# A two-layer attention and expert kernel: new instruction orders, the first unit's row maxima in PSUM, GpSimd's subtractions in halves

### What does this kernel compute?

```python
x = x + _L0_xattn_ref(_layernorm(x), ctx, ctx, gamma)   # 8 heads of 8 rows each, softmax over L = 256
x = x + _L0_ffn_ref(_layernorm(x), ...)                  # shared expert + 16 routed experts, top 4
x = x + _L1_xattn_ref(_layernorm(x), ctx, ctx, ...)      # 8 heads over the last axis, scores 64 x 64
x = x + _L1_ffn_ref(_layernorm(x), w1, w2, w3)           # rmsnorm, 8-bit activations, ternary weights
# first attention, of x and ctx as (64, 64, 256), h = 8 heads of 8 rows each:
qk = jnp.einsum('bhdq,bhdl->bhql', qh, kh) / sqrt(8)
ret = gamma * jnp.einsum('bhql,bhdl->bhdq', softmax(qk), vh)
# experts: silu(x @ wg.T) * (x @ wu.T) @ wd.T, weighted by `combine`, summed over all 16, plus the shared one
```

### What was edited?

All five lists are reordered (no step but W is added or left out; the lists of ScalarE, VectorE and TensorE are cut here). On TensorE there were 24 W steps of unit 0 and 14 of unit 3; there are now 31 and 6. On the DMA queue the projections (0I1) now stand ahead of the first two weight groups (0L0 256 KB, 0L1 512 KB), and the 2176 KB load of the down weights (0L9) stands behind all the other expert weights and the last block's. Unit 0's row maxima (mneg, 128x32) go to 32 columns of OD. Each GpSimd subtraction is two of half the columns.

```diff
@@ -48,49 +48,48 @@
 RING = True
 ORDER = {
     "SP": """
-    0N0 0N1 1N1 2N0 0L2 1N0 0L0 0L1 0I1 0L3 2N1 0L9 0L4 3N0 0L6 0L5 0L7 0L8 2A2 2A3 0I0 3N1 2P0 0L10 0L11 1M0
-    3A2 2M0 3A3 1G0 3P0 2G0 3M0 3G0 0D25 1D25 2D25 3D25
+    0N0 0N1 2N0 2N1 1N1 0L2 1N0 0I1 0L0 0L1 0L3 0L4 0L5 0L6 0I0 0L8 3N0 0L7 2A2 2A3 2P0 0L10 0L11 1M0 0L9 3N1
+    3A2 2M0 1G0 3A3 3P0 2G0 3M0 3G0 0D25 1D25 2D25 3D25
     """,
     "POOL": """
-    0I0 0A0 0I1 0I2 1A0 0I3 2A0 0U0 0U1 0U2 0U3 0U4 0U5 0U6 0U7 0U8 3A0 0R0 0C0 1R0 2R0 0D2 1C0 0D17 3R0 2C0 1D2
-    2D2 1D17 3C0 2D17 3D2 3D17
+    0I0 0A0 0I1 0I2 0I3 1A0 0U0 0U1 0U2 0U3 0U4 2A0 0U5 0U6 0U7 0U8 3A0 0R0 1R0 0C0 0D2 2R0 1C0 3R0 2C0 1D2 0D17
+    2D2 3C0 1D17 2D17 3D2 3D17
     """,
     "ACT": """
-    0A2 0A3 0K0 0O0 1A2 0U0 0U1 1A3 0U2 1P0 0C2 1P1 0U3 1C2 2A2 1K0 1P2 0U4 0X0 0X1 2A3 0X2 0X3 0U5 0X4 0X5 0X6
-    0U6 0X7 0U7 0G0 0U8 3A2 2K0 0R2 0R3 0Q0 0E0 0Q1 0E1 1X0 1X1 0T0 0T1 1X2 1X3 0E2 1X4 1X5 0E3 0T2 0Q3 0T3 0E4
-    0T4 3A3 0E5 0E6 1X6 0T5 1X7 2X0 1G0 2X1 0T6 0E7 2X2 0E8 2X3 0T7 0T8 2X4 2X5 2X6 2X7 0C3 1R2 1R3 2G0 0C5 1E0
...
-    3D16 3D28 3D24
+    0A2 0A3 0K0 1A2 0O0 1P0 0U0 0C2 1A3 0U1 1P1 0U2 1C2 0U3 0U4 2A2 1P2 1K0 0U5 0U6 0X0 0X1 0X2 0X3 2A3 0X4 0X5
+    0X6 0X7 0U7 0G0 0U8 2K0 0R2 0R3 0Q0 0Q1 0E0 0E1 1X0 1X1 0T0 0T1 1X2 1X3 0E2 1X4 1X5 0E3 0T2 0Q3 0E4 0Q4 3A3
+    0T3 0T4 3A2 1X6 0E5 1X7 0E6 1G0 0T5 0T6 2X0 2X1 0E7 0E8 2X2 2X3 0T7 0T8 2X4 2X5 2X6 2X7 0C3 1R2 1R3 2G0 0C5
...
+    2D24 3D24
     "DVE": """
-    0A0 0I1 0A1 0A2 0I0 0A3 0I4 0O1 1A0 1A2 0I3 0I5 1A1 0H0 1A3 0H1 2A0 0H2 0H3 0H4 0H5 0H6 0H7 0I2 2A2 0M0 2A1
-    3A0 2A3 1H0 1H1 1H2 1H3 0F0 0Q0 0R0 1H4 1H5 0R1 1H6 1H7 0R2 1M0 0R4 2H0 2H1 3A2 0R5 0E0 0R6 0Y0 0E1 0Y1 0S0
-    0Q3 0E2 0Y2 0E3 2H2 2H3 0Y3 2H4 2H5 3A1 0E4 0Y4 2H6 2H7 0E5 3A3 0Y5 2M0 0E6 0Y6 0Q4 0Q5 0E7 0Y7 0E8 0Y8 1F0
...
-    3D15 3D16 3D17 3D28 3D18 3D19 3D20 3D21 3D22 3D26 3D23 3D27 2D25 3D25
+    0I0 0A0 0I1 0A1 0A3 0I4 0A2 0O1 0I5 1A2 1A0 0I3 1A1 0H0 0H1 1A3 0H2 0H3 2A0 0H4 0H5 0H6 0H7 0M0 2A1 0I2 2A3
+    3A0 2A2 1H0 1H1 1H2 1H3 0F0 0Q0 0R0 1H4 1H5 0R1 1H6 1H7 0R2 0R4 1M0 2H0 3A1 0R5 2H1 0E0 0R6 0E1 0Y0 0Y1 0S0
+    0Q3 0Q4 0E2 0Y2 2H2 2H3 0E3 0Y3 2H4 2H5 0E4 0Y4 2H6 2H7 3A2 3A3 2M0 0E5 0Y5 0E6 0Y6 0E7 0E8 0Y7 0Y8 1F0 1R0
...
+    3D16 1D25 3D17 3D28 3D18 3D19 3D20 3D23 3D21 3D26 3D22 3D27 2D23 2D25 3D25
     "PE": """
-    0K0 0W0 0W1 0O0 0O1 0H0 0C2 0H2 1C2 0H4 0H6 1K0 0W2 0W3 0W4 0W5 0M0 0W6 0X0 0W7 0W8 0W9 0W10 0X2 0V0 0X4 0V1
-    0X6 0W11 0V2 1H0 0V3 1H2 0W12 0G0 0W13 2K0 0W14 1H4 0W15 0W16 0W17 0W18 0W19 0W20 1H6 0W21 0R1 0R3 1M0 2H0
-    0E0 0E1 1X0 0T0 0W22 0W23 0S0 0T1 1X2 1V0 0E2 1X4 0E3 0T2 0Z0 2H2 0Z1 0E4 2H4 0T3 0Z2 0E5 2H6 0Z3 0T4 1V1
-    0E6 2M0 1V2 1X6 0T5 0Z4 0Z5 2X0 1V3 0T6 0E7 2X2 0E8 0T7 2V0 0Z6 2X4 0T8 0Z7 0Z8 2V1 2X6 2V2 0C3 1R1 0C4 1R3
-    2V3 3H0 1E0 1E1 0C6 2C2 1T0 0C7 1E2 1T1 1Z0 1E3 1T2 1Z1 3H2 1E4 1T3 3K0 1E5 0C10 1Z2 3H4 1T4 1Z3 1E6 2R1 1T5
-    1Z4 3H6 1E7 1T6 1Z5 1E8 2R3 3M0 1T7 1Z6 0D11 2E0 0D12 0D14 1T8 1Z7 2E1 3X0 2T0 1Z8 2E2 2T1 3X2 3V0 2E3 2T2
...
-    3W4 3W5 0D25 3C6 3C7 3C9 3C8 1D24 3W6 2D24 3W7 1D25 3W8 3D11 3D12 3D14 2D25 3W9 3W10 3W11 3W12 3W13 3D24
-    3D25
+    0W0 0W1 0W2 0W3 0W4 0W5 0K0 0O1 0W6 0O0 0W7 0C2 0H0 0W8 0W9 0W10 0W11 0W12 0H2 1C2 0H4 0W13 0W14 0W15 0W16
+    0H6 1K0 0W17 0W18 0W19 0W20 0W21 0M0 0W22 0X0 0W23 0W24 0W25 0W26 0X2 0V0 0X4 0V1 0X6 0V2 1H0 0W27 0V3 1H2
+    0G0 2K0 1H4 0W28 1H6 0R1 0R3 1M0 2H0 0E0 0E1 1X0 0W29 0T0 0S0 0T1 1X2 1V0 0E2 1X4 0E3 0W30 0T2 2H2 0Z0 0Z1
+    0E4 2H4 0Z2 0T3 1V1 2H6 0E5 0T4 0Z3 1X6 0E6 2M0 1V2 1V3 0Z4 0T5 0T6 2X0 0E7 0E8 2X2 2V0 0Z5 0Z6 0T7 2X4 0T8
+    0Z7 0Z8 2V1 2X6 2V2 0C3 1R1 0C4 1R3 2V3 3H0 1E0 1E1 0C6 2C2 1T0 0C7 1E2 1T1 1Z0 3H2 1E3 1Z1 1T2 1T3 1E4 1Z2
+    3H4 1Z3 1T4 1E5 0C10 1E6 3H6 1T5 1Z4 1E7 1T6 3K0 1Z5 1E8 2R1 1Z6 0D11 3M0 1T7 0D12 0D14 1T8 1Z7 2E0 2R3 2E1
...
+    2C4 3T4 3E5 3E6 2C6 3Z2 2C7 3T5 3T6 3Z3 2C10 3E7 1D11 3Z4 1D12 3E8 3Z5 3T7 1D14 3Z6 3T8 3Z7 3Z8 2D11 2D12
+    2D14 3C3 3C4 3C9 3C6 3W0 3C7 3C8 3W1 3W2 0D24 1D24 0D25 3W3 3D11 3D12 3D14 1D25 2D24 2D25 3W4 3W5 3D24 3D25
     """,
 }
 
@@ -565,8 +564,11 @@
             def split_weights(_, k):
                 n = group_at[k + 1] - group_at[k]
                 pool.wait_ge(split_h.sem, k + 1)
-                pool.tensor_tensor(wgu_l[:, group(k)], stage_at[k % 4][:, 0:n], wgu_h[:, group(k)].bitcast(F32),
-                                   ALU.subtract).then_inc(split_l.sem, 1)
+                for i in range(2):
+                    half = slice(i * n // 2, (i + 1) * n // 2)
+                    ins = pool.tensor_tensor(wgu_l[:, group(k)][:, half], stage_at[k % 4][:, half],
+                                             wgu_h[:, group(k)][:, half].bitcast(F32), ALU.subtract)
+                ins.then_inc(split_l.sem, 1)
 
             def router(u, k):
                 if k == 0:
@@ -857,13 +859,15 @@
                 if k == 0 and u > 0:
                     dve.wait_ge(mhl_ready.sem, mhl_ready.at(u - 1))
                 dve.wait_ge(s1_ready.sem, s1_ready.at(u, k))
-                dst = mneg[:, :, :].rearrange("p c (g s) -> p g c s", g=4)[:, g0:g0 + 2, :, s]
+
+                kept = OD[:, 0:32].rearrange("p (c h) -> p c h", c=2) if u == 0 else mneg
+                dst = kept[:, :, :].rearrange("p c (g s) -> p g c s", g=4)[:, g0:g0 + 2, :, s]
                 dve.tensor_reduce(dst, score_buffer(u, "H", k)[:, :, :].rearrange("p v (c l) -> p v c l", c=2),
                                   AX.X, ALU.max, negate=True).then_inc(s1_read.sem, 1)
                 if k == 7:
                     dve.wait_ge(s1_read.sem, s1_read.at(u, k))
                     if u == 0:
-                        maxima = mneg[:, :, :].rearrange("p c (g s) -> p c g s", g=4)
+                        maxima = kept.rearrange("p c (g s) -> p c g s", g=4)
                         high, low = (mhl_0[:, :, :, 4 * i:4 * i + 4] for i in range(2))
                     else:
                         if u > 1:
```

More of the change, by code:

```diff
@@ L57 @@
+    2D2 3C0 1D17 2D17 3D2 3D17
     """,
     "ACT": """
-    0A2 0A3 0K0 0O0 1A2 0U0 0U1 1A3 0U2 1P0 0C2 1P1 0U3 1C2 2A2 1K0 1P2 0U4 0X0 0X1 2A3 0X2 0X3 0U5 0X4 0X5 0X6
-    0U6 0X7 0U7 0G0 0U8 3A2 2K0 0R2 0R3 0Q0 0E0 0Q1 0E1 1X0 1X1 0T0 0T1 1X2 1X3 0E2 1X4 1X5 0E3 0T2 0Q3 0T3 0E4
-    0T4 3A3 0E5 0E6 1X6 0T5 1X7 2X0 1G0 2X1 0T6 0E7 2X2 0E8 2X3 0T7 0T8 2X4 2X5 2X6 2X7 0C3 1R2 1R3 2G0 0C5 1E0
-    0Q4 1E1 0C6 1T0 0Q5 1E2 1T1 2C2 1T2 1E3 1T3 1E4 3K0 1E5 1T4 1E6 2R2 1T5 1E7 1T6 2R3 1T7 1E8 0D11 0D12 2E0
@@ L63 @@
-    0D14 1T8 2E1 2T0 3X0 3X1 2T1 2E2 3X2 3X3 2T2 2E3 3X4 3X5 2E4 2T3 3X6 3X7 3G0 1C3 2T4 2E5 0D16 2E6 0D28 1C5
-    2T5 1C6 3C2 2T6 2E7 2E8 3R2 2T7 3R3 2T8 3E0 3E1 3T0 3T1 3E2 3E3 3T2 3T3 0D24 3E4 3E5 2C3 3T4 3E6 2C5 3T5 2C6
-    1D11 3E7 3T6 3E8 1D12 1D14 3T7 1D16 3T8 1D28 2D11 2D12 3C3 2D14 2D16 2D28 3C5 3C6 1D24 2D24 3D11 3D12 3D14
-    3D16 3D28 3D24
+    0A2 0A3 0K0 1A2 0O0 1P0 0U0 0C2 1A3 0U1 1P1 0U2 1C2 0U3 0U4 2A2 1P2 1K0 0U5 0U6 0X0 0X1 0X2 0X3 2A3 0X4 0X5
+    0X6 0X7 0U7 0G0 0U8 2K0 0R2 0R3 0Q0 0Q1 0E0 0E1 1X0 1X1 0T0 0T1 1X2 1X3 0E2 1X4 1X5 0E3 0T2 0Q3 0E4 0Q4 3A3
@@ new lines @@
+    0T3 0T4 3A2 1X6 0E5 1X7 0E6 1G0 0T5 0T6 2X0 2X1 0E7 0E8 2X2 2X3 0T7 0T8 2X4 2X5 2X6 2X7 0C3 1R2 1R3 2G0 0C5
+    1E0 1E1 0C6 1T0 2C2 1T1 1E2 1E3 1T2 1T3 1E4 1T4 1E5 1E6 1T5 1E7 1T6 0Q5 3K0 2R2 1E8 0D11 1T7 0D12 1T8 0D14
+    2E0 2R3 2E1 2T0 3X0 3X1 2E2 2T1 0D16 3X2 3X3 2E3 3X4 3X5 2T2 3X6 3X7 2T3 2E4 3G0 2E5 1C3 2T4 2T5 2E6 1C5 2E7
+    1C6 2T6 3C2 2E8 3R2 3R3 2T7 2T8 3E0 3E1 3T0 3E2 3T1 0D28 3T2 3E3 3E4 2C3 3T3 3T4 3E5 2C5 3E6 2C6 3T5 3T6 3E7
+    1D11 1D12 3E8 1D14 3T7 3T8 1D16 1D28 2D11 2D12 2D14 3C3 2D16 2D28 3C5 3C6 0D24 1D24 3D11 3D12 3D14 3D16 3D28
@@ L67 @@
+    2D24 3D24
     """,
     "DVE": """
-    0A0 0I1 0A1 0A2 0I0 0A3 0I4 0O1 1A0 1A2 0I3 0I5 1A1 0H0 1A3 0H1 2A0 0H2 0H3 0H4 0H5 0H6 0H7 0I2 2A2 0M0 2A1
-    3A0 2A3 1H0 1H1 1H2 1H3 0F0 0Q0 0R0 1H4 1H5 0R1 1H6 1H7 0R2 1M0 0R4 2H0 2H1 3A2 0R5 0E0 0R6 0Y0 0E1 0Y1 0S0
-    0Q3 0E2 0Y2 0E3 2H2 2H3 0Y3 2H4 2H5 3A1 0E4 0Y4 2H6 2H7 0E5 3A3 0Y5 2M0 0E6 0Y6 0Q4 0Q5 0E7 0Y7 0E8 0Y8 1F0
-    0J0 0C0 1R0 0C1 1R1 0C4 1R2 1R4 3H0 3H1 1E0 0C6 1Y0 1R5 1R6 1E1 1Y1 0C7 1E2 1Y2 2F0 1E3 1Y3 3H2 3H3 0C9 2R0
-    1E4 0C10 1Y4 1E5 2R1 3H4 1Y5 3H5 0D0 1E6 0D3 1Y6 3H6 3H7 1E7 0D4 1Y7 0D5 0D9 0D6 2R2 0D7 0D8 3M0 1E8 1Y8 2R4
@@ L74 @@
[L74 to L78, removed]
@@ L79 @@
-    3C6 2D20 2D21 2D26 3C7 2D22 2D27 3C10 3D0 3D3 3D4 3D5 3D6 3D7 1D23 3D8 3D9 1D25 2D23 3D10 3D12 3D13 3D14
-    3D15 3D16 3D17 3D28 3D18 3D19 3D20 3D21 3D22 3D26 3D23 3D27 2D25 3D25
+    0I0 0A0 0I1 0A1 0A3 0I4 0A2 0O1 0I5 1A2 1A0 0I3 1A1 0H0 0H1 1A3 0H2 0H3 2A0 0H4 0H5 0H6 0H7 0M0 2A1 0I2 2A3
+    3A0 2A2 1H0 1H1 1H2 1H3 0F0 0Q0 0R0 1H4 1H5 0R1 1H6 1H7 0R2 0R4 1M0 2H0 3A1 0R5 2H1 0E0 0R6 0E1 0Y0 0Y1 0S0
+    0Q3 0Q4 0E2 0Y2 2H2 2H3 0E3 0Y3 2H4 2H5 0E4 0Y4 2H6 2H7 3A2 3A3 2M0 0E5 0Y5 0E6 0Y6 0E7 0E8 0Y7 0Y8 1F0 1R0
@@ new lines @@
+    0J0 0C0 1R1 0C1 0Q5 0C4 1R2 1R4 3H0 3H1 1E0 1E1 1Y0 0C6 1R5 1R6 0C7 1Y1 2F0 1E2 1Y2 1E3 1Y3 3H2 3H3 1E4 0C9
```

(19 more changed lines are left out.)

### What does the profiler show before the change?

The page is one execution under the profiler, slowest core; times in us unless marked ns, Lnnn a source line. Parts: engine busy times, 40 slices in busy tenths (PEclk is TensorE's granted clock), DMA queues, the critical chain, the costliest instruction groups (busy, mean ns, idle before and its releaser), DMA issues.

```text
span 224.1 us, 3927 instructions; the slowest of 8 cores (220.3 to 224.1 us)
## 1 busy us (share of the span) xinstructions
PE 194.3 (87%) x1364; PEld 138.7 (62%) x1364; DVE 164.7 (73%) x450; ACT 111.2 (50%) x232; POOL 38.5 (17%) x43
## 2 busy tenths in 40 slices
PE   1867599997789999979989999999999999977754
PEld 0755475476556766646767777666867777845531
DVE  4697930369995996386899997624788779999773
ACT  3456458730688228665652345845542432542341
POOL 7427844670000000020000100000000010110100
PEclk9999755566799999999999999999999999999996
DMA  6999999469320002260100000001000000000001
GB/s 121 278 306 315 234 228 236 135 136 271 116 72 3 0 0 79 53 136 8 44 0 1 0 9 0 1 3 28 21 0 3 1 0 4 0 0 23 3 23 47
DMA packets 10139, 16.46 MB, mean 73 GB/s; under 512 B 2024, under 2 KB 7560, under 8 KB 9864
## 3 DMA queue, kind: packets, MB, share of 16 engines
q1 hardware_dynamic: 8856, 14.64, 23.8%
q10 hardware_dynamic: 1264, 1.57, 3.0%
HBM read 12.44 MB, written 2.88 MB: 68 GB/s over the span
## 4 chain that ended last, share of the span: by engine, by line
PE 49%; DVE 28%; issue 8%; DMA 5%; SPq 5%; ACT 3%; POOL 1%; POOLq 0%; ACTq 0%; DVEq 0%
PE GU L1281 14%; DVE mneg L861 9%; PE Y L1301 8%; PE OD L1232 7%; SPq L523 4%; DVE taken L893 3%; PE S L1208 3%; DMA proj<-in_w_proj 2%; PE GU L1289 2%; DVE work L954 2%; PE GU L1313 2%; DMA taken<-od_sb 2%; PE Y L1130 2%; PE S L1244 1%; DVE work L938 1%
## 5 line engine op out<-in xcount | busy, mean ns | idle before, releaser
L1281 PE MATMUL GU<-wgu_h,yT_split 128*128 128x512 f32 (+1 forms) x144 | 52.8, 416 | 0.3
L1301 PE MATMUL Y<-wd,work 128*128 128x256 f32 x136 | 35.1, 384 | 0.1
L861 DVE TENSOR_REDUCE mneg<-S 128x4 f32<-128x1024 f32 x27 | 32.2, 1219 | 2.0 <-PE S L1178 1.7
L644 ACT ACTIVATE E<-S 128x1024 f32<-128x1024 f32 x30 | 29.7, 1025 | 7.8 <-PE S L1208 4.8
L1281 PEld LDWEIGHTS GU<-wgu_h,yT_split 128*128 128x128 f32 x144 | 27.4, 194 | 9.7 <-issue 2.4
L1281 PE MATMUL GU<-wgu_l,yT_split 128*128 128x512 f32 (+1 forms) x72 | 28.0, 389 | 0.0
L1301 PEld LDWEIGHTS Y<-wd,work 128*128 128x128 f32 x136 | 23.9, 190 | 4.1 <-issue 0.8
L681 ACT ACTIVATE work<-GU 128x256 f32<-128x256 f32 (+1 forms) x36 | 13.4, 373 | 23.9 <-PE GU L1281 23.9
L938 DVE SCALAR_TENSOR_TENSOR work<-work,GU 128x256 f32<-128x256 f32 (+1 forms) x36 | 14.5, 402 | 12.6 <-ACT work L681 12.4
L690 ACT COPY work<-GU 128x256 f32<-128x256 f32 (+1 forms) x36 | 13.0, 361 | 21.5 <-PE GU L1289 21.2
L568 POOL TENSOR_TENSOR wgu_l<-late,wgu_h 128x1024 fp32r<-128x1024 f32 (+1 forms) x9 | 20.0, 2243 | 9.8 <-ACT wgu_h L604 9.7
(11 more groups left out here) (206 smaller groups left out, 328.5 us busy)
## 6 DMA issues: line engine op xcount, KB each, us to landing
late<-in_w_gu SPq DMA_DIRECT2D x8, 512.0 KB, 7.0
wd<-in_w_d SPq DMA_DIRECT2D x1, 2176.0 KB, 13.0
aug<-rows SPq DMA_DIRECT2D x8, 192.0 KB
late<-in_w SPq DMA_DIRECT2D x1, 1408.0 KB, 8.0
rows<-xs SPq DMA_DIRECT2D x4, 256.0 KB, 5.2
aug<-rows ACTq DMA_DIRECT2D x4, 192.0 KB
taken<-od_sb SPq DMA_DIRECT2D x24, 32.0 KB, 1.9
late<-in_w SPq DMA_DIRECT2D x1, 640.0 KB, 5.8
```

What stands on the lines that cost most here:

```text
L644: act.activation(E[m % 2][:, g0:g0 + 2, :, :].rearrange("p a b c -> p a (b c)"), score_buffer(u, "X", k)[:, :, :], ACT.Exp, scale=float(DH ...
L861: dve.tensor_reduce(dst, score_buffer(u, "H", k)[:, :, :].rearrange("p v (c l) -> p v c l", c=2), AX.X, ALU.max, negate=True).then_inc(s1_ ...
L1281: ins = pe.matmul(GU[m % 2][:, 0:width], b[:, c, :], a[:, at:at + width], start=(i == 0), stop=(i == len(parts) - 1))
L1301: ins = pe.matmul(Y[:, 0:L], hT[m % 3][:, i * P:(i + 1) * P], wd[:, e, :], start=(e == 0), stop=(e == NX - 1))
```

### What were the times without the change?

| | |
|---|---|
| time, median of 3 runs | 226.38 us (226.3 to 226.5) |
| profiled execution, its own time | 226.05 us |
| its span, slowest core (0) | 224.1 us (others 220.3 to 223.2) |
| mean granted TensorE clock, cores | 0.913 to 0.941 |
| PE, DVE, ACT, POOL busy | 194.3, 164.7, 111.2, 38.5 us |
| chain that ended last, by engine | PE 49%, DVE 28%, issue 8%, DMA 5%, SP queue 5%, ACT 3% |
| HBM read | 12.44 MB |

### What was expected?

The prediction took TensorE as the limit from about 65 to 200 us and unit 0's single chain at the head; 226.4 us less 1.5 at the head, nothing net elsewhere, gave 224.9 us, between 222.4 and 227.4 us.

### Did it help?

Change in run time: +1.1%.

The changed kernel is slower: 229.22 us (228.7 to 232.04) against 226.44 us for the kernel before on the same chip, a ratio of 1.0111 with a 95% interval of 1.0081 to 1.0141. The prediction was 224.9 us, between 222.4 and 227.4 us. In some runs of most kernels here the cores of a die show a lower granted clock and the time is longer; the ratios and intervals here leave such runs out, the medians and ranges do not.

What follows compares the result with a forecast made beforehand.

Steps and rivals of the forecast that it cites:

- The earlier load of the projections: At the head: projections queued ahead of two weight groups, 640 KB or about 2.5 us, of which 1.5 us comes through.
- the sum: Whole kernel: 226.4 us less 1.5 at the head, nothing net at the middle and the end, gives 224.9 us.
- The late load of the down weights: At the head: lets the other weight groups in sooner and takes some work off; no size given.
- Nothing net at the middle and the end: Behind the head: new orders only pack TensorE's stretch a little better, as expert and score matmuls are the same; 0 us net.
- The 40 us stretch read before: Middle, from 120 us: TensorE 39.84 us busy of 40, so TensorE was taken as the limit there.
- The maxima in PSUM save nothing: Unit 0's reductions at the head: they read as much as before, so no saving that could be priced.
- the halves cost about 1 us of GpSimd off the chain: GpSimd's subtractions: nine more instructions cost perhaps 1 us, off the chain, with 9.8 us of idle before them.
- The strongest way to the other side: Head: seven more idle matmuls or longer low clock delay exponentials 2 us beyond the gain, 227.4 us; slower by over 0.2%: 0.27.

### Why was the prediction wrong?

**The main cause.** The kernel became slower (229.22 us against 226.44) because the new list of ScalarE puts the rounding of weight group 6 ahead of unit 0's first exponential. That group's load landed at about 31 us on the slowest core, the scores were ready at 26.6 us, and ScalarE stood idle for 6.06 us in front of the load. With that one step put behind four exponentials, and nothing else touched, the kernel took 223.23 us: 6.0 us less (5.7 by the ratios to the kernel before), and 1.4% faster than the kernel before. The first exponential then ended at 27.6 us instead of 32.4, and the first expert step at 55.8 us instead of 60.7. The Trainium skill ("TensorE: Matmul & The Clock Gate", section "Architectural detail: the array is 16× 32×32, not 1× 128×128") states that ScalarE's and VectorE's queues are strictly first in, first out; this trace agrees, for an exponential whose scores were ready at 26.6 us began at 32.05 us behind a rounding that began at 31.10 us.

**The earlier load of the projections takes about 1.5 us off the head: right up to the last reduction, wrong for the head.** Unit 0's last reduction, the last of the eight row-maximum steps, ended at 24.7 us instead of 26.7. But the sum took this gain to the end, and the first expert step ended later, at 60.7 us instead of 59.4. With the wait of ScalarE gone it ended at 55.8 us, 3.6 us earlier than before, so 1.5 us was also too small for what the new orders can take off the head. With 15 of the 17 idle matmuls of that stretch taken out (and the one step on ScalarE moved in both kernels) the reduction ended at 24.2 us against 24.0, so the 2 us come from the order of loads and steps and not from the idle matmuls.

**The late load of the down weights lets the other weight groups in sooner and takes some work off the head: this step failed.** It named the reason for the new order, and the sum gave it no term, neither a gain nor a wait. The groups' roundings did move forward in ScalarE's list, two of them past exponentials, and one of the two was not ready. Its load waited for a staging buffer that GpSimd's subtraction gave back at 21.8 us, and took 9.26 us more. I read the queue of loads and TensorE's list and left ScalarE's out. The gain of 2.0 us at the last reduction had become a loss of 1.1 us at the first exponential (32.4 against 31.3 us), and on the worst core of each kernel that exponential ended at 34.3 us against 31.7. The wait depends on when the load lands, so it also spreads the cores, and the metric takes the slowest.

**Nothing net at the middle and the end: wrong, by about 0.8 us.** From unit 1's to unit 3's first experts the new lists take 63.9 us instead of 62.5, with TensorE's idle time up from 1.22 to 3.06 us and the same 420 matmuls. The 40 us stretch read before showed TensorE almost always busy, and it is as busy there after the change (39.82 us against 39.84); but its stretch began at 120 us, and the waits stand outside it, at 113 to 116 us and at 160 us. The last stage lost another 1.2 us (33.4 against 32.2). Against that the stage from unit 0's to unit 1's first experts gained 1.3 us and unit 3's experts 0.5 us; the four stages behind unit 0's first experts together lose about 0.8 us. Of the middle loss only this is shown, that it is in the lists: with the old lists and the new code the stage took 62.4 us. Moving two of VectorE's quotient steps back by one expert group made it 65.7 us, and changing TensorE's order at two places as well 64.1 us. A part may be one more step put ahead of a transfer: VectorE stood idle for 1.0 to 1.6 us in front of the rows of unit 2's quotient, and not at all before; in a run in which it idled 0.2 to 0.3 us the stage took 63.0 us. No run changed that wait alone, so the cause stays open. Of the end, part is shown: with 14 idle matmuls there again instead of 6, the granted clock from 204 to 214 us was 1.00 instead of 0.66 and the stage 0.8 us shorter; but the clock stayed high there in one run with 6 as well.

**The maxima in PSUM save nothing, the halves cost about 1 us of GpSimd off the chain: right in price, and off the chain only with the old lists.** The subtractions took 21.4 us instead of 20.0, and with the old lists the code alone ran at 226.49 us, a ratio of 1.0026 (0.9999 to 1.0054). In the new lists 4.97 us of subtractions stand on the chain, ahead of the load that ScalarE waited for. Two halves take 2.42 us where one subtraction took 2.24, so of these two groups the halving makes perhaps 0.4 us, an estimate from the means.

**The strongest way to the other side, more idle matmuls and a longer low clock at the head: right side, wrong mechanism.** It named 227.4 us, though a delay of 2 us more than the head gains makes 228.4 us from 226.4. The time did end on that side, but the granted clock up to the first expert step averaged 0.77 against 0.76 before (medians of the cores; the stretch ahead of a core's first record counts as 1.00), so the records show no longer low clock. And taking 15 idle matmuls out of the head, with the one step on ScalarE moved, changed the time from 223.23 to 222.99 us, which is no difference.

### What carries over to other kernels?

When a change reorders queues, go through the list of every engine that waits in order, and for each step that moved forward ask when its input lands, from the trace, against when the step behind it is ready: here one rounding with a load landing at 31 us, put ahead of an exponential ready at about 27 us, cost 6.0 us. Price it where a chain has nothing beside it: a gain made earlier on the same chain (2.0 us here) is lost in such a wait, and comes back when the wait goes. A local repair of waits deep in a packed schedule can make a larger one next to it, so look at the whole stage's length and not at the wait that was removed.

### What did the runs show of the hardware?

- A wait can cost again behind itself. After TensorE had waited 2.21 us in the middle of the experts, its granted clock went from 1.00 to 0.57 over the next 4 us, and the stage was 1.8 us longer than in the changed kernel (65.7 us against 63.9) where its idle time had grown by 0.5 us. The Trainium skill ("TensorE: Matmul & The Clock Gate", section "HAM oscillation — how this bites in real kernels") tells of waits for data between groups of matmuls that bring the clock down to its low level, 1.2 of 2.4 GHz. The run with two of VectorE's quotient steps one expert group later agrees in kind, with a wait shorter than those of that section's example; its 0.57 is a mean over 4 us in most of which the clock stood at its low level. In the changed kernel one core of eight shows the same fall at that place behind waits of 1.18 and 0.54 us, and its stage took 65.7 us too, while a core with waits of 1.06 and 0.53 us kept 1.00.
- The same last stage, with the same list, took 31.5 to 35.3 us, by where the low clock fell: 31.6 us (median) in the run with the two quotient steps later, where the clock from unit 3's last expert step on stayed at its high level until about 220 us, and 35.2 us in the run with TensorE's order changed at two places in the middle as well, where it stood at its low level from about 203 us to the end on five cores.
- The low clock stood through a stretch in which TensorE hardly paused: in the kernel before it was 15.51 us busy of the 16 us from 28 us on, mostly with score matmuls of 24 rows and products 32 columns wide, and the granted clock was 0.50 there.
- In the first 20 us the clock of the page says 1.00, but in the kernel before four projection matmuls took 2.04 us at 13.13 us and 1.13 us at 107.39 us. The matmuls' own durations are the surer sign of the level there.
